# Latent attention's key mask: from TensorE's score sums into VectorE's row maximum

## What was changed

Line 873's products go. In the latent block VectorE takes the maximum with another instruction: it adds `masked_keys` (0 or -2^100, the same row on all 128 partitions) to the scores of one query tile, writes the sums back over them in PSUM, and gives the row maximum as a second output (`accum_out`), starting from -2^127. That is two instructions of 128x256 a head where there was one of 128x512. `masked_keys` is made by one instruction over 128 partitions instead of two over one each; `keep_row` arrives by one transfer that repeats the row on 128 partitions (256 B each) instead of two transfers of 256 B; GpSimd's clearing, VectorE's wait for it and TensorE's wait for `masks_ready` go. Nothing is changed in the cross block, which shares the old line 1716. The order table is a new one for all engines.

```diff
-                for r in (0, 64):
-                    sp.dma_start(L.keep_row[r:r + 1, :], keep_row_d[n:n + 1].bitcast(U8)).then_inc(L.masks_in.sem, 16)
+                sp.dma_start(L.keep_row[:], keep_row_d[n:n + 1].bitcast(U8).rearrange("a s -> (a s)").partition_broadcast(P))\
+                    .then_inc(L.masks_in.sem, 16)
...
-                if it:
-                    wait(*L.pv_done.at(it - 1, 16))
-                nc.gpsimd.memset(L.mask_row[:].bitcast(F32), 0.0).then_inc(L.rows_cleared.sem, 1)
-                yield
...
-                            pe.wait_ge(*L.masks_ready.at(it, 1))
...
-                                      start=(qt == 0), stop=(a == CROSS and qt == 1), skip_group_check=True)
-                            if a == CROSS and qt == ST - 1:
+                                      start=(qt == 0), stop=(a != SELF and qt == 1), skip_group_check=True)
+                            if a != SELF and qt == ST - 1:
                                 last.then_inc(L.scores.sem, 1)
...
-                    if a == LATENT:
-                        for qt in range(ST):
-                            for i in pair:
-                                last = mm(L.half(i % 4, qt), onerow(i), L.mask_row[rows(a, i)],
-                                          start=False, stop=(qt == 1), skip_group_check=True)
-                                if qt == ST - 1:
-                                    last.then_inc(L.scores.sem, 1)
...
-                    dve.wait_ge(*L.rows_cleared.at(it, 1))
-                    for r in (0, 64):
-                        ins = ts(L.mask_row[r:r + 1, :], L.keep_row[r:r + 1, :], 0.0, -BIG, ALU.is_equal, ALU.mult)
-                    ins.then_inc(L.masks_ready.sem, 1)
+                    ts(L.masked_keys[:], L.keep_row[:], 0.0, -BIG, ALU.is_equal, ALU.mult).then_inc(L.masks_ready.sem, 1)
...
+                    elif a == LATENT:
+                        for i in (h,):
+                            for qt in range(ST):
+                                scored = L.half(i % 4, qt)
+                                last = nc.vector.tensor_tensor_reduce(
+                                    out=scored, in0=scored, in1=L.masked_keys[:], scale=1.0, scalar=-LOWEST,
+                                    op0=ALU.add, op1=ALU.max, accum_out=mx[:, qt, i:i + 1])
```

More of the change, by code:

```diff
@@ L45 @@
 BIG = 2.0 ** 100
+LOWEST = 2.0 ** 127
 SELF, CROSS, LATENT = range(3)
@@ L101 @@
 PLACED = ["1010", "0100", "1100", "0010"]
-(R_PLACE, R_EYE, R_CAUSAL, R_SEL64, R_SEL32, R_ONE, R_END) = columns(8 * P, 192, 2 * P, HEADS, HEADS, 1)
+(R_PLACE, R_EYE, R_CAUSAL, R_SEL64, R_SEL32, R_END) = columns(8 * P, 192, 2 * P, HEADS, HEADS)
 (T_COS, T_SIN, T_FAST, T_END) = columns(ST * P, ST * P, R_END)
@@ L140 @@
     "PE": [
[10 rows of a table removed]
-    "ACT": [
[6 rows of a table removed]
-    "DVE": [
[6 rows of a table removed]
[11 rows of a table added]
+    ],
+    "ACT": [
[6 rows of a table added]
+    ],
+    "DVE": [
[6 rows of a table added]
+    ],
     "POOL": [
-        1, 2, 1, 16, 16, 8, 8, 9, 10, 1, 16, 16, 8, 8, 8, 8],
+        0, 1, 1, 16, 16, 8, 8, 8, 8, 1, 17, 16, 8, 8, 8, 1, 1, 8,
+    ],
 }
@@ L238, in __init__ @@
                 self.key_bias = m("key_bias", ST)
-                self.mask_row = m("mask_row", S, F32R)
+                self.masked_keys = m("masked_keys", S)
                 self.max = m("max", ST * HEADS)
@@ L250, in __init__ @@
                 self.v_cleared = s("v_cleared")
-                self.rows_cleared = s("rows_cleared")
                 self.masks_ready = s("masks_ready")
@@ L432, in sel @@
             return fast[rows(a, h), at:at + 1].to_broadcast([P // SHARE[a], P])
-        def onerow(h):
-            return fast[rows(LATENT, h), R_ONE:R_ONE + 1].to_broadcast([64, P])
         def sums(a, h):
@@ L1521, in masks @@
                     dve.wait_ge(L.inputs_in.sem, it * 16 + 16)
-                    dve.wait_ge(L.masks_in.sem, it * 64 + 64)
+                    dve.wait_ge(L.masks_in.sem, it * 48 + 48)
                     step.done(ts(L.sq[:, 0:S], L.expert_i[:], 1.0, None, ALU.is_equal))
@@ L1894, in tables @@
                     fast[r, R_SEL64 + h] = -1.0
-    fast[[0, 64], R_ONE] = 1.0
     return const, (b.view(np.uint32) >> 16).astype(np.uint16), trig
```

## The program it belongs to

```python
q, k, v = heads(layernorm(x) @ Wq * scale), heads(media @ Wk), heads(media @ Wv)   # 16 heads of 64
sim = jnp.einsum('bhid,bhjd->bhij', q, k)                        # 256 queries by 256 keys
sim = jnp.where(media_mask[:, None, None, :], sim, finfo.min)    # some keys are masked
attn = jax.nn.softmax(sim, axis=-1)
out = jnp.einsum('bhij,bhjd->bhid', attn, v)
x = x + jnp.tanh(attn_gate) * (heads_joined(out) @ Wo)
```

## The kernel as it stood

| | |
|---|---|
| three executions | 741.29, 741.35, 744.04 us; median 741.35 |
| profiled execution, first to last instruction | 742.2 us |
| busy: PE, DVE, ACT, POOL | 674.3, 406.9, 360.5, 107.6 us |
| mean granted TensorE clock | 0.945 of full speed |

### One profiled run, no edit

How to read it: one execution, slowest core, us unless ns; L and a number is a source line. 1 busy time by engine, 2 the same in 40 slices (tenths; PEclk the granted TensorE clock), 3 DMA queues, 4 the chain that set the end, 5 groups by cost and what they waited for, 6 DMA issues and landing times.

```text
span 742.2 us, 13196 instructions
## 1 busy us (share of the span) xinstructions
PE 674.3 (91%) x5482; PEld 530.8 (72%) x5482; DVE 406.9 (55%) x837; ACT 360.5 (49%) x715; POOL 107.6 (14%) x140
## 2 busy tenths in 40 slices
PE   5997998789999999999889889887999999999995
PEld 4886765468796777778667777654788967776984
DVE  2778536665584555341457873547566745545315
ACT  4522453559542666553433324435483445676424
POOL 0100001552000333200001000025410002332000
PEclk9995999979999999999989969989699999999998
DMA  8142000100131000050400200012020210000000
GB/s 285 48 176 86 2 2 29 57 23 11 69 127 45 1 2 1 1 192 1 185 29 1 83 4 2 2 29 79 1 79 1 87 84 1 2 1 1 1 1 28
DMA packets 6842, 34.47 MB, mean 46 GB/s; under 512 B 1536, under 2 KB 3072, under 8 KB 5248
## 3 DMA queue, kind: packets, MB, share of 16 engines
q1 hardware_dynamic: 5344, 26.78, 9.9%
q10 hardware_dynamic: 1440, 6.86, 2.6%
HBM read 32.59 MB, written 1.05 MB: 45 GB/s over the span
## 4 chain that ended last, share of the span: by engine, by line
PE 79%; DVE 13%; ACT 5%; issue 2%; DMA 1%; SPq 0%; POOL 0%; DVEq 0%; POOLq 0%; ACTq 0%
PE ps_A L947 5%; PE ps_B L947 5%; PE ps_A L734 5%; PE ps_B L734 4%; PE ps_A L910 3%; PE ps_B L910 3%; PE ps_B L1024 3%; PE ps_A L1024 3%; PE ps_A L1062 2%; PE ps_B L1062 2%; PE ps_B L1074 2%; PE ps_A L1074 2%; PE ps_A L1103 2%; PE ps_A L858 2%; PE ps_A L1092 2%
## 5 line engine op out<-in xcount | busy, mean ns | idle before, releaser
L1716 DVE TENSOR_REDUCE max_B<-ps_B 128x2 f32<-128x512 f32 x64 | 40.4, 684 | 20.7 <-PE ps_B L873 10.9
L1197 ACT ACT_TABLE_LOAD x39 | 50.0, 1283 | 0.7
L1716 DVE TENSOR_REDUCE max_A<-ps_A 128x2 f32<-128x512 f32 x64 | 39.9, 683 | 12.4 <-PE ps_A L873 7.6
L563 POOL TENSOR_TENSOR xv_A<-big_A 128x256 f32<-128x256 f32 x24 | 17.4, 732 | 199.7 <-ACT big_A L1379 105.4
L563 POOL TENSOR_TENSOR xv_B<-big_B 128x256 f32<-128x256 f32 x24 | 18.0, 756 | 187.0 <-ACT big_B L1379 99.5
L910 PE MATMUL ps_A<-q_A,kz_A 64*128 64x256 f32 (+1 forms) x320 | 33.3, 321 | 3.4 <-ACT big_A L1379 2.1
L1379 ACT ACTIVATE big_A<-ps_A 128x384 f32<-128x384 f32 (+1 forms) x48 | 23.6, 542 | 26.1 <-PE ps_A L921 26.0
L910 PE MATMUL ps_B<-q_B,kz_B 64*128 64x256 f32 (+1 forms) x320 | 32.5, 313 | 4.0 <-ACT big_B L1379 3.3
L734 PE MATMUL ps_B<-q_B,kz_B 128*128 128x256 f32 x264 | 35.1, 289 | 1.0 <-DVE q_B L1605 1.0
L734 PE MATMUL ps_A<-q_A,kz_A 128*128 128x256 f32 x264 | 36.0, 298 | 0.0
L734 PEld LDWEIGHTS ps_A<-q_A,kz_A 128*128 128x128 f32 x264 | 34.3, 203 | 1.8 <-issue 1.5
(11 more groups left out here) (411 smaller groups left out, 1643.0 us busy)
## 6 DMA issues: line engine op xcount, KB each, us to landing
ffn_w<-in_l1m SPq DMA_DIRECT2D x2, 3072.0 KB, 10.4
ffn_w<-in_l2f SPq DMA_DIRECT2D x2, 3072.0 KB, 10.2
attn_w<-in_l1a SPq DMA_DIRECT2D x2, 2048.0 KB, 9.6
v_B<-in_l1d ACTq DMA_DIRECT2D x2, 1408.0 KB, 6.0
v_A<-in_l1d ACTq DMA_DIRECT2D x2, 1408.0 KB, 6.0
attn_w<-in_l2q SPq DMA_DIRECT2D x2, 1024.0 KB, 5.0
attn_w<-in_l2q SPq DMA_DIRECT2D x4, 512.0 KB, 4.7
v_A<-in_gm SPq DMA_DIRECT2D x2, 512.0 KB, 5.7
```

Of the source, the lines that this page charges most:

```text
L563: nc.gpsimd.tensor_tensor(L.key_sums(a, i), p[:, 0:S], p[:, S:2 * S], ALU.add)\
L1197: nc.scalar.preload_act_table_set(name)
L1716: last = nc.vector.tensor_reduce(mx[:, :, h], L.ps[:, h % 4, :].rearrange("p (q k) -> p q k", q=ST), AX.X, ALU.max)
```

## Measured

New time over old: 0.990, so faster.

The changed kernel takes 736.7 us (median of four runs, 731.5 to 738.8), the kernel before 742.7 beside it (741.3 to 748.5): ratio 0.990, 95% interval 0.986 to 0.994. So it is faster by about 1%. The profiled execution has a span of 736.5 us and a time of 738.55. Every timed run here lies 1.7 to 2.1 us above its own span. A span of 742.2 therefore belongs to a time of about 744 and not to the median of 741.35 beside which it was put; the forecast took its saving off the median, so its sum is not touched by this.

What follows compares the result with a forecast made beforehand. The prediction took TensorE to bound the kernel, with short stretches on VectorE. Its terms, -4.7 + 0.96 - 1.11 = -4.85 us, off the median 741.35 gave 736.5 us; own range 732 to 738, over all cases 732 to 750.

Steps and rivals of the forecast that it cites:

- the stated signs of it: 5354 products, none at the mask's line; lane B's pass 0 turn 7.7 us behind first scores; latent stretches 5 us shorter.
- the signs of being wrong: VectorE read of 0.1 us or more, turns waiting in five halves, VectorE's chain share well over 13%, or waits for ScalarE.
- The products, 20 x 0.235 = 4.7: Latent stretches: 20 groups of line 873's mask products leave TensorE's chain at 0.235 us each, saving 4.7 us.
- A head on VectorE, 0.84: Latent maxima: two new instructions without overlap take 0.84 us a head, 0.24 over the old pace.
- rival 1: VectorE bounds the maxima through a separate read, 0.20 us a pass: 1.24 a head, +13.7 us, 755 us; chance 0.23.
- Rival 3's bound of 0.66: Latent maxima: VectorE's passes overlap, 0.66 us a head, -7.2 us in all, 734 us; shares the forecast's chance of 0.50.
- Lane B's first half in pass 0, +0.96: Little else for TensorE, so VectorE's maxima lengthen this half from 6.79 to 7.75 us, a loss of 0.96.
- Lane A's second half in pass 0, -1.11: Half ending on VectorE: 8.57 us after, against 9.68 with the new table's extra weigh piece, a gain of 1.11.
- The table elsewhere, 0: Pieces moved elsewhere by the new order, above all at pass 1's end: 0, with 2 us either way.
- The halves named as bare, nearly bare and covered: Two halves end on VectorE; three have 8.8 to 8.9 us of TensorE work against VectorE's 8.57; three have 9.7 to 11.
- The formula: Change in us at h a head: -4.7 + (8h - 5.76) + (8h - 7.83) + three times 8h's excess above 7.0.
- -4.85: Whole kernel: the forecast's sum in us, -4.7 + 0.96 - 1.11, with the table at 0.

Runs made afterwards that it cites:

- the new table without a mask: Changed kernel with the old reduce over bare scores, so no key mask in the latent maxima, its order table kept: 0.990 to the kernel before, 736.5 us.
- The two spliced kernels: Old order up to the last turn, the changed kernel's order after: with the new maximum 0.997, 740.4 us; without key mask in the latent maxima 0.988, 734.1 us.
- one reduce more: Changed kernel with one unused reduce of 128x256 added ahead of the two passes of each latent head: 1.002 to the kernel before, 745.5 us.
- no mask: Changed kernel with the old reduce over bare scores, no key mask in the latent maxima, here under the old order table: 0.992 to the kernel before, 736.9 us.
- the first six kernels: Kernel before, changed kernel, new maximum under old table, old maximum under new table, and no key mask in the latent maxima under each table: ratios to before 0.988 to 0.998 not all listed.
- two reduces more: Changed kernel with two unused reduces of 128x256 added ahead of the two passes of each latent head: 1.038 to the kernel before, 770.7 us.
- The two kernels without a mask under the old order: No key mask in the latent maxima: old order throughout, 0.992, 736.9 us; old order up to the last turn, then the new one, 0.988, 734.1 us.

## Looking back

### Why the prediction was right, point by point

The time came out at 736.7 for a forecast of 736.5, with the stated signs of it: 5354 products, a turn of lane B's first half later than before, no mask slots on the chain, both latent stretches 5.0 us shorter (1.9 of it by the table). But that it lies 0.2 us from the forecast is luck: the change itself brought less than forecast, the table brought what the forecast put at nothing, and the kernel before ran at 742.7 beside it and not at 741.35. One of the signs of being wrong came out as well, a read of 0.1 us or more on VectorE (143 ns); it didn't carry the loss that it stood for, because the next pass starts under it.

- **The products, 20 x 0.235 = 4.7.** Taking the six halves that these 20 groups lie in, the new table without a mask saves 4.1 us (1.01 + 0.38 + 0.49 + 0.94 + 0.90 + 0.37), with the new maxima 3.9. In pass 1 the first half is counted here from its first maximum; from its first scores (588.44 and 591.76) it gains 0.71 and not 0.49, so the sums are 4.3 and 4.1. The term was right, but for some 0.5 us. Of that, 0.2 is in that same half, where the changed kernel's chain leaves TensorE at 597.46 for VectorE (`x_B`), and with the new maxima 0.2 more is in lane A's first half of pass 0, which has the wait for a bank at 255.20.
- **A head on VectorE, 0.84.** It is 0.765. The read is a separate instruction, so the mechanism of rival 1 is there, but its price on the chain is 0.06 and not 0.20, and the pass itself overlaps with it. Rival 3's bound of 0.66 was too low by the reads, 2 x 0.06.
- **Lane B's first half in pass 0, +0.96.** From the first scores to the turn, as the forecast counts, it takes 7.45 us (230.71 to 238.16) where 7.75 was forecast: the pace was lower than taken, and a pause of 0.15 between heads (232.84 to 232.99 in the trace) made up part of it. That is +0.66 against the kernel before, and +0.79 against the old maximum under the same table (6.66, and there it isn't VectorE that ends the half). In the table above, which counts from the first maximum, it is 6.82 - 5.85 = +0.97.
- **Lane A's second half in pass 0, -1.11.** It lasts 8.7 us from its first scores (287.14) to the turn (295.84), near the 8.57 forecast, but not by the path forecast: the turn doesn't wait for VectorE. TensorE waits 0.50 for a bank at 291.12, the chain then goes through the exponentials (292.62 to 294.19), and a weigh piece ends the half. And what it was set against, 9.68 us, does not exist. With the old maximum under the new table the chain shows the half from 287.63 to 296.55:

```profile
287.63 0.43 PE ps_A L864 x4
...
293.33 1.57 ACT big_B L1381 x4
...
296.55 0.25 PE ps_A L892 x8
```

  8.92 us, and it too ends behind ScalarE's exponentials. So 0.22 us were gained and not 1.11. Adding the moved weigh piece's whole 1.44 to the old half's length was the error: TensorE stood idle there for 1.14 us before the turn (295.64, above), and the piece went into that wait in part, so that it made the half longer by only 0.68.
- **The table elsewhere, 0.** This is the step that failed: "The same work is done, so I put it at 0". With the old maximum the new table makes the latent stretches 1.9 us and the end 2.4 us shorter (81.1 to 78.8); in the changed kernel the end is 2.2 shorter than before. The two spliced kernels show the end's part to be its own order. On the chain of that stage VectorE had 7.0 us before and has 3.5 after: before, it does lane A's closing products and squares (`gm_fuse`) and then lane B's (731.47 to 736.58), after, lane B's alone (728.60 to 731.21), since the new order puts lane A's last layer between the pieces of lane B's feed-forward layer. Where the two begin on the chain, before and after:

```profile
731.47 0.70 DVE xl_A L1558
```

```profile
728.60 0.70 DVE xl_B L1545
```

- **Where the cover is.** The halves named as bare, nearly bare and covered are, with one reduce more, those that pay (nearly) in full, in part and (two of three) little. Lane A's first half in pass 0 was called covered and was not: it pays 1.5 us there, and 1.2 under the old table (25.0 us from turn to turn with the new maximum, 23.8 with no mask). The formula lets VectorE hold TensorE up at the turn alone; the third pair's wait for a bank is a second place, and the one in this half (0.52 us in the changed kernel, 1.14 with one reduce more).

The sum by the stages of the profiled executions: the change under its own table -4.98 + 1.84 = -3.1, where -4.85 was forecast; the table -4.1 (1.9 in the latent stretches, 2.2 at the end), where 0 was. That is -7.2 us, more than half of it from the term that the forecast put at nothing. The other stretches were 1.5 us longer, hence 5.7 between the spans; the medians differ by 6.0.

The new table is also what makes the new maximum pay: under the old one it gives back 4.6 of the 5.6 us.

### What to carry to other kernels

Work moved from the bounding engine to one that is idle half of the time is paid where that engine ends a stretch: list the stretches, the cover of each in us and the new pace, and the sum follows. Look for every place inside a stretch where the bounding engine can wait for the other, such as a buffer that has to come free, and not only for the end. Where a stretch's content moves as well, work its length out anew from its pieces instead of adding to the old one. An order made anew is a change of its own, to be timed with the old instructions, even where "the same work is done". When the runs spread as widely as the effect, compare the lengths of stages that have the same granted clock.

### What was not expected of the hardware

**The granted clock fell in some of the stretches in which TensorE waited.** In the latent stretches of the first six kernels it is 1.00. With two reduces more it is not. The first half of lane B, in stretches of 5 us (length, TensorE busy, its products, granted clock), two more reduces and then the changed kernel, both from 0.17 us before the first maximum:

```profile
229.00:234.00 5.00, 3.16 (x14) 1.00 0.01 2
234.00:239.00 5.00, 4.08 (x8) 0.53 0.00 0
239.00:244.00 5.00, 3.54 (x19) 0.50 0.00 0
244.00:249.00 5.00, 4.68 (x46) 0.95 0.00 0
```

```profile
231.17:236.17 5.00, 4.63 (x21) 1.00 0.00 2
```

With 14 products in five microseconds where the changed kernel has 21, TensorE went to 1.2 GHz (0.50 to 0.53) for about ten, and was back at 2.4 when the products came densely again. (The changed kernel's next five, with 31 products and 3.42 us busy, stay at 1.00.) Waiting alone doesn't tell when the clock falls. With one reduce more TensorE stood idle for 2.24 us before the turn at 240.10, and the clock stayed full there; it fell behind a shorter wait, 1.61 us for a bank, that ended at 297.34:

```profile
237.00:240.00 3.00, 0.86 (x3) 1.00 0.00 0
...
294.00:297.00 3.00, 1.67 (x16) 1.00 0.00 0
297.00:300.00 3.00, 2.66 (x22) 0.61 0.00 0
```

What makes the difference isn't shown here. TensorE's busy time in pass 0 is 65.5 us with two reduces more against 59.4 in the changed kernel, for the same products (508 and 506 are recorded); that may be part of the 6.6 us by which the formula fell short, but how much of it reaches the end wasn't separated.

**One program, two lengths.** The two kernels without a mask under the old order run the same instructions up to the last turn, yet one profiled execution gets there at 661.0 us and the other at 654.0. The same stretch between two turns, in the one and in the other:

```profile
491.80:517.75 25.95, 23.80 (x213) 14.27 (x217) 11.53 (x21) 10.45 (x21) 11.29 (x16) 0.57 0.01 1
```

```profile
488.11:511.35 23.24, 20.66 (x212) 12.34 (x212) 11.53 (x21) 10.61 (x22) 11.30 (x16) 0.72 0.00 1
```

2.7 of the 7 us are here, with a granted clock of 0.57 against 0.72. That is as much as most of the effects in this study, and why its verdicts rest on stages.
